# Key parts stored in DRAM once, and a wait of TensorE moved within the experts

## The edit

The key parts are stored in DRAM once, without the second copy, so that each store has half the bytes. A half of the heads is loaded by two loads of 64 partitions, each of which reads its source twice; the semaphore counts follow. In the experts TensorE's wait for the second zeroing of the banks stands behind the first gate and up products of the second half, ahead of the first down products. The loops of all five engines are written out in Python (ScalarE, VectorE and GpSimd have the same edit as those shown), so that the program has more instructions and no loop in the experts.

```diff
@@ attention, DMA queue
                         for i in range(PARTS):
                             for r in range(2):
-                                sp.dma_start(kparts_dram[half, r, :, i, :, c:c + n].rearrange("e x t -> x e t"),
-                                             kpart[i][r * WIDE:(r + 1) * WIDE, c:c + n].bitcast(F32).unsqueeze(1)
-                                             .to_broadcast([WIDE, PARTS, n])).then_inc(kpart_out, 16)
+                                sp.dma_start(kparts_dram[half, r, i, :, c:c + n],
+                                             kpart[i][r * WIDE:(r + 1) * WIDE, c:c + n].bitcast(F32)).then_inc(kpart_out, 16)
 
                 def stack_keys(b, half):
                     sp.wait_ge(kpart_out, b * 256 + 128 * half + 128)
-                    sp.dma_start(kstk[:, half * HPAIRS:(half + 1) * HPAIRS, 0:T].bitcast(F32),
-                                 kparts_dram[half].rearrange("r e i (d m) t -> (r e i d) m t", m=HPAIRS)
-                                 ).then_inc(kstk_in[half], 16)
+                    for r in range(2):
+                        sp.dma_start(kstk[r * SROWS:(r + 1) * SROWS, half * HPAIRS:(half + 1) * HPAIRS, 0:T].bitcast(F32),
+                                     kparts_dram[half, r].rearrange("i (d m) t -> (i d) m t", m=HPAIRS).unsqueeze(0)
+                                     .to_broadcast([PARTS, PARTS * HD, HPAIRS, T])).then_inc(kstk_in[half], 16)
...
@@ attention, TensorE
-                        pe.wait_ge(kstk_in[0], b * 16 + 16)
+                        pe.wait_ge(kstk_in[0], b * 32 + 32)
                     if u == UH:
-                        pe.wait_ge(kstk_in[1], b * 16 + 16)
+                        pe.wait_ge(kstk_in[1], b * 32 + 32)
...
@@ experts, DMA queue
                 for half in range(2):
-                    with sp.Fori(0 if half else SEAM, GROUPS // 2) as q:
+                    for q in range(0 if half else SEAM, GROUPS // 2):
...
@@ experts, TensorE
                             up_step(half, n, p, j, k)
+                            if n == GROUPS * PAIR:
+                                pe.wait_ge(zeroed, 2)
                             if s:
                                 down_step(n, p, *STEPS[s - 1])
...
                 for half in range(2):
                     if half:
-                        pe.wait_ge(zeroed, 2)
                         pe.wait_ge(xr_half, 64)
                         pe.wait_ge(w["r_low"], B)
-                    with pe.Fori(0 if half else SEAM, GROUPS // 2) as q:
+                    for q in range(0 if half else SEAM, GROUPS // 2):
                         pair(half, q, False)
...
@@ program
-    kparts_dram = nc.dram_tensor("kparts", [2, 2, PARTS, PARTS, WIDE, T], F32).ap()
+    kparts_dram = nc.dram_tensor("kparts", [2, 2, PARTS, WIDE, T], F32).ap()
```

More of the change, by code:

```diff
@@ L1237, in _ @@
                 for half in range(2):
-                    with act.Fori(0 if half else SEAM, GROUPS // 2) as q:
+                    for q in range(0 if half else SEAM, GROUPS // 2):
                         pair(half, q, False)
@@ L1335, in _ @@
                         dve.tensor_scalar(w["b2_bc"][:, :], w["b2_bc"][:, :], w["tanh_g"][:, 3:4], None, ALU.mult)
-                    with dve.Fori(0 if half else SEAM, GROUPS // 2) as q:
+                    for q in range(0 if half else SEAM, GROUPS // 2):
                         pair(half, q, False)
@@ L1382, in _ @@
                 for half in range(2):
-                    with pool.Fori(0 if half else SEAM, GROUPS // 2) as q:
+                    for q in range(0 if half else SEAM, GROUPS // 2):
                         pair(half, q, False)
```

## What the kernel has to compute

```python
q = proj(layernorm(x), Wq, bq); k = proj(ctx, Wk, bk); v = proj(ctx, Wv, bv)   # 16 heads of 16, T = 1601
probs = softmax(mask(clip(q @ k.T / 4, -50, 50)))
x = x + tanh(g_xattn[0]) * layernorm(0.05 * ((probs @ v) @ Wo.T + bo)) * ln_gamma + ln_beta   # gate on the whole
# 32 experts, 8 of them for each token, rw the weights of the chosen ones
for e in range(32):
    acc += (silu(xn @ w_gate[e]) * (xn @ w_up[e])) @ w_down[e] * w_e
x = x + tanh(g_ffn[0]) * acc
# then a second block: linear attention and a quantised feed-forward ("tail")
```

## Baseline

| what | value |
| --- | --- |
| time, median of 3 | 1482.06 us (1481.11 to 1482.65) |
| profiled execution | 1485.79 us, span 1483.8 us |
| TensorE busy | 1351.4 us, 91% of the span |
| VectorE busy | 1051.1 us, 71% |
| ScalarE busy | 833.3 us, 56% |
| GpSimd busy | 385.2 us, 26% |
| HBM read, written | 150.35 MB, 68.45 MB |
| stores kparts<-kpart | 64 of 400.5 KB and 64 of 400.0 KB, 5.6 and 5.9 us to landing |
| loads kstk<-kparts | 16 of 3202.0 KB, 11.9 us to landing |
| queues for instructions | 106 packets, 1.42 MB |

### One profiled run, no edit

How to read it: one execution, slowest core, us unless ns; L and a number is a source line. 1 busy time by engine, 2 the same in 40 slices (tenths; PEclk the granted TensorE clock), 3 DMA queues, 4 the chain that set the end, 5 groups by cost and what they waited for, 6 DMA issues and landing times. The chain is left out here.

```text
span 1483.8 us, 25737 instructions
## 1 busy us (share of the span) xinstructions
PE 1351.4 (91%) x9838; PEld 961.4 (65%) x9838; DVE 1051.1 (71%) x1921; ACT 833.3 (56%) x1176; POOL 385.2 (26%) x461
## 2 busy tenths in 40 slices
PE   3999999999999999999999799999899999767774
PEld 3747648548457467476484488888688888645552
DVE  4487596686785876976866667556556666569985
ACT  3494693783963945937838733433233333248875
POOL 1030232121211301321220124112122121237765
PEclk9999999999999999999999899999999999898875
DMA  7844916808628448269089383353523525100000
GB/s 213 280 184 140 329 56 209 328 5 282 252 62 305 171 119 316 104 198 330 10 260 308 102 212 91 86 139 96 127 75 79 144 74 133 58 1 8 15 8 28
DMA packets 118490, 220.26 MB, mean 148 GB/s; under 512 B 44168, under 2 KB 86352, under 8 KB 116336
## 3 DMA queue, kind: packets, MB, share of 16 engines
q1 hardware_dynamic: 117456, 216.21, 46.7%
q0 software_dynamic: 928, 2.62, 0.6%
HBM read 150.35 MB, written 68.45 MB: 147 GB/s over the span
## 5 line engine op out<-in xcount | busy, mean ns | idle before, releaser
L827 ACT ACTIVATE probs<-ps 128x1024 f32<-128x1024 f32 (+1 forms) x416 | 413.9, 1027 | 33.0 <-PE ps L695 33.0
L942 DVE TENSOR_SCALAR probs<-probs,prob_max 128x1024 f32<-128x1024 f32 (+1 forms) x416 | 335.8, 821 | 71.4 <-ACT probs L827 65.7
L712 PE MATMUL ps<-probs,vaug 128*32 128x256 f32 (+1 forms) x3328 | 264.2, 391 | 8.9 <-DVE probs L942 8.3
L695 PEld LDWEIGHTS ps<-qstk,kstk 64*128 64x128 f32 (+1 forms) x1664 | 120.1, 180 | 166.4 <-ACT probs L827 116.3
L695 PE MATMUL ps<-qstk,kstk 64*128 64x256 f32 (+1 forms) x1664 | 205.5, 327 | 3.8 <-ACT probs L827 2.8
L1224 ACT CAST h_hi<-hw 128x512 fp32r<-128x512 f32 x96 | 59.5, 620 | 205.1 <-DVE hw L1312 205.1
L1308 DVE TENSOR_TENSOR hu<-sg,wb 128x512 f32<-128x512 f32 x96 | 91.9, 958 | 85.3 <-ACT sg L1222 84.9
L1122 PE MATMUL ps<-xnT,whi_g 128*128 128x512 f32 x384 | 123.8, 404 | 13.7 <-POOL wlo_d L1356 7.4
L784 ACT ACTIVATE ek<-ps 128x256 f32<-128x256 f32 (+1 forms) x104 | 39.7, 382 | 159.1 <-PE ps L615 159.1
L1122 PE MATMUL ps<-xnT,whi_u 128*128 128x512 f32 x384 | 122.3, 400 | 6.0 <-DVE hw L1312 6.0
L1314 DVE TENSOR_TENSOR h_lo<-hw,h_hi 128x512 fp32r<-128x512 f32 x96 | 67.5, 703 | 65.9 <-ACT h_hi L1224 65.9
(11 more groups left out here) (234 smaller groups left out, 2658.5 us busy)
## 6 DMA issues: line engine op xcount, KB each, us to landing
kstk<-kparts SPq DMA_DIRECT2D x16, 3202.0 KB, 11.9
kparts<-kpart SPq DMA_DIRECT2D x64, 400.5 KB, 5.6
kparts<-kpart SPq DMA_DIRECT2D x64, 400.0 KB, 5.9
wb<-wT_rows SPq DMA_DIRECT2D x34, 384.0 KB, 5.4
ctxT_raw<-ctxT SPq DMA_DIRECT2D x16, 800.5 KB, 7.4
ctx<-ctx SPq DMA_DIRECT2D x8, 1536.0 KB
wb<-wT_rows SPq DMA_DIRECT2D x34, 256.0 KB, 5.1
qstk<-qparts SPq DMA_DIRECT2D x16, 512.0 KB, 4.6
```

The lines of the kernel that those rows point to most:

```text
L695: mm = pe.matmul(ps[0:n, c:c + S], kstk[rows, h // 2, t * P:t * P + n], qstk[rows, h // 2, :], start=True, stop=True)
L712: mm = pe.matmul(ps[32 * j:32 * j + 32, c:c + S], vaug[0:n, t, h * VW:h * VW + 32], probs[0:n, u % PROBS, COL[j]:COL[j] + S], start=(t == ...
L827: act.activation(probs[0:n, u % PROBS, :], ps[0:n, c:c + 2 * BANK], ACT.Exp).then_inc(exp_done, 1)
L942: dve.tensor_scalar(probs[0:n, u % PROBS, :], probs[0:n, u % PROBS, :], PROB_MIN, w["prob_max"][0:n, c:c + 1], ALU.max, ALU.min).then_inc( ...
```

## A guess before measuring

TensorE was taken to bound the kernel in attention and experts; 0.5 us (stores) + 4.5 us (experts' halves) + 2 us (loops) = 7 us less, giving 1475 us, range 1470 to 1480 us.

## Timing with the edit

Run time went up by 92.0%.

The changed kernel takes 2852.14 us in the median of four runs (2831.25 to 2875.99), against 1482.36 us before: a ratio of 1.9195, 95% interval 1.9087 to 1.9304. The profiled execution, 2875.99 us, is the longest of the four and counts as slow, so the ratio is that of the other three, and its single times are some 1% above the median.

The account below looks back on a forecast made before the run.

Parts of the forecast that it names:

- Off the path: In attention, TensorE never waits for keys and once 1.0 us for queries, so the key-store traffic doesn't bound the time.
- The way to the other side: At the start of eight sequences, two loads outlast one, keys land last, some 2 us each: 1491 us; slower 0.05.
- Stores of half the bytes: In attention, halving the key stores removes about 26 MB of writes; gain at most 1.0 us, taken as 0.5 us.
- The change of the experts' halves: Between the experts' halves, moving TensorE's wait for zeroed banks behind gate and up products gains 4.5 us.
- the doubt about the clock: Between the experts' halves, the clock may still fall in the shorter wait, leaving a gain near 2.8 us.
- Loops written out: In the experts, writing loops out removes a jump on every engine at six seams; at most 3.5 us, taken as 2.

## Afterwards

### Why the prediction was wrong

The prediction was 1475 us, 7 us less; measured were 2852.14 us.

**The main cause.** The new load of the keys puts the two copies, a broadcast of two, outermost in its source, and such a transfer runs on two of the 16 DMA engines. In the middle of TensorE's wait for it the engines are 0.13 busy at 32 GB/s, with just two packets in flight, and a half of the keys takes 109.9 us from its issue to the first product that uses it; the one load of before landed in 11.9 us. TensorE waits 1331.8 us for keys, and for queries that are held up behind them, where it waited 1.0 us. Two copies in DRAM loaded with an outermost dimension of 2, nothing read twice, were as slow (2933.37 us, 0.13 busy); one load of 128 partitions with an outermost dimension of 4 had twice as many engines busy (0.25), half the waits (696.8 us, against 1387.4 us) and took 2240.74 us, though it differs from the kernel before by a row of padding alone; and the changed kernel with four loads of 32 partitions, 32 outermost, took 1492.79 us. The Trainium skill, "DMA: Bandwidth & Descriptors", section "Why a DMA increments its semaphore by 16 and not by 1", says that a transfer gets the largest number of engines, up to 16, that divides the slowest dimension of both its sides, dimensions of size 1 left aside. The traces agree, with 0.13 and 0.25 of the engines busy for 2 and 4.

**"Off the path."** This is the step that failed. TensorE never waited for the keys and 1.0 us for the queries, and from this the prediction concluded that the traffic of the keys is off the path; its sum has 0.5 us for the smaller stores and no term for the new loads. That nobody waits says nothing of the slack that is left: by the landing records of the kernel before, the first half of the keys landed 9.1 to 12.9 us ahead of the first score of its sequence, and the second half 4.7 to 9.3 us ahead of the first product that used it. The new loads took some 98 us longer. They move the same bytes, but the shape of their source changed from one dimension of 128 rows to a dimension of 2 outside one of 32, and that was not priced.

**The way to the other side.** The prediction named a way in which the change could lose, with a chance of 0.05 for a slower kernel: the two loads take longer than the one, and the keys become the last operand to land at the start of each sequence. That way was the one taken, but its size was wrong, 2 us for each sequence, 1491 us in all. Measured were two waits in each sequence, one of 89 us at its start (there the queries, held up behind the keys, landed last, 8.4 to 8.9 us after them) and one of 78 us for the second half of the keys. It said of the two loads that they "read each row twice"; this is not what makes them slow, as two copies that were each read once, with 2 outermost, took 2933.37 us.

**Stores of half the bytes.** Predicted were 0.5 us. The smaller stores with fast loads were not tried, so no run shows this term. Where the keys were loaded by four loads of 32 partitions, the kernel took 1492.79 us with the smaller stores and both copies read from the same rows, and 1572.29 us with the doubled stores and each copy read from its own; the loads landed equally late in both (up to 23.4 and 24.8 us).

**The change of the experts' halves.** Forecast was that TensorE's wait for the zeroed banks shrinks from 6.22 to some 3.4 us and that this is worth 4.5 us, a value between 5.5 us at full clock and 2.8 us if the clock falls all the same. The wait is 3.06 us, and the second step's first down product stands 4.1 us earlier after the zeroing. The mechanism held, and so did the doubt about the clock: behind the shorter wait it fell too, but came back sooner (0.92 of full speed over the 22 us around it, against 0.84 before).

**Loops written out.** Predicted were 2 us, of at most 3.5 us in which TensorE idles in six passes of the looped experts. In 54 us of these it idled 0.59 us before and 0.40 us after, which for six passes is 1.1 us. With the experts' part of the change alone the kernel took 1479.41 us, 3.5 us less than the 1482.89 us of the kernel before, where 4.5 and 2 us were forecast; as 4.1 us of gain stand at the change of halves, little is left for the loops, and their term was sized too high.

### What to carry to other kernels

Before a broadcast is moved from a store into a load, write down both access patterns of the new transfer, and look at the outermost dimension after merging: here 2 in place of 128 meant two DMA engines, and 109.9 us until the keys could be used in place of a landing after 11.9 us. A transfer on which nobody waits is only free as long as its own duration stays; the slack must be read from landing times and first uses (here 4.7 to 12.9 us), not from the absence of a wait. A DMA share that stood at 2 or 4 parts of 16 (0.13, 0.25) while every engine waited was the mark of a transfer that wasn't spread.

### What the runs showed of the hardware that was not expected

- The slow loads also held up the transfers issued behind them on the same queue. In one sequence the issues of the eight query stores behind the loads on two engines took 87.6 us in place of 5.4 us, and in the median the stores landed after 25.9 and 28.0 us instead of 10.3 and 9.9 us. A wait is put down to the operand that lands last: 710.1 us stand against the queries, but the keys landed only 8.4 to 8.9 us before the first score in each sequence.
- Each of the two or four engines that carried the keys alone moved some 16 GB/s: 32 and 33 GB/s on two, 64 GB/s on four (one load of 128 partitions with 4 outermost in its source).
- Four loads of 32 partitions took up to 23.4 and 24.8 us for the same 3.2 MB that one load of 128 partitions brought in 11.1 to 14.0 us, with the engines 0.92 busy at 215 GB/s, against 0.96 at 337 GB/s. From one copy or from two made no difference that shows.
- A wait of TensorE half as long did not spare it the lower clock. After the wait of 3.06 us, with products at full clock ahead of it, the granted clock still fell to half, as it had with the wait of 6.22 us: a pair of gate products 2.2 us after the wait's end took 1.05 us instead of 0.63 us.
